# Delta of a gated scan: dot products on VectorE and a broadcast through DRAM, in place of eight matmuls a group

**Trace summary.** How to read it: one execution, slowest core, us unless ns; L and a number is a source line. 1 busy time by engine, 2 the same in 40 slices (tenths; PEclk the granted TensorE clock), 3 DMA queues, 4 the chain that set the end, 5 groups by cost and what they waited for, 6 DMA issues and landing times.

```text
span 4996.4 us, 62773 instructions; the slowest of 8 cores (4986.1 to 4996.4 us)
## 1 busy us (share of the span) xinstructions
PE 4924.0 (99%) x22976; PEld 2238.9 (45%) x22976; DVE 1819.4 (36%) x2906; ACT 1082.1 (22%) x1646; POOL 125.5 (3%) x241
## 2 busy tenths in 40 slices
PE   7999999999999999999999999999999999999989
PEld 3444444444444444444444444444444444444434
DVE  6243341433415344152441524424244342433311
ACT  3222213222122211213112131121312203222111
POOL 0111110000000000000000000000000000000000
PEclk9999999999999999999999999999999999999999
DMA  9989999988774856658576565665656556565553
GB/s 249 174 144 191 163 175 223 182 224 210 195 191 134 214 141 174 177 145 203 144 167 173 149 198 144 181 164 161 192 145 186 160 160 194 144 185 144 160 153 117
DMA packets 373496, 865.63 MB, mean 173 GB/s; under 512 B 184528, under 2 KB 184656, under 8 KB 368848
## 3 DMA queue, kind: packets, MB, share of 16 engines
q1 hardware_dynamic: 178560, 697.48, 47.0%
q0 software_dynamic: 34128, 124.27, 15.8%
q10 hardware_dynamic: 160512, 39.87, 6.5%
HBM read 868.32 MB, written 77.59 MB: 189 GB/s over the span
## 4 chain that ended last, share of the span: by engine, by line
PE 97%; DMA 1%; DVE 0%; issue 0%; ACTq 0%; ACT 0%; SPq 0%; DVEq 0%; POOL 0%; POOLq 0%
PE ps L303 62%; PE ps L443 30%; PE ps L406 4%; DMA X<-x_in 1%; DMA BT<-HID 1%; PE ps L314 0%; ACTq L582 0%; DMA W<-w_G 0%; DVE BN L678 0%; ACTq L587 0%; ACT BT L570 0%; DVE HID L702 0%; DVE TMP L696 0%; SPq L239 0%; DVE GTGG L741 0%
## 5 line engine op out<-in xcount | busy, mean ns | idle before, releaser
L303 PE MATMUL ps<-BT,W 128*128 128x512 bf16 x10240 | 2220.5, 380 | 25.2 <-DMA BT<-HID 23.2
L443 PE MATMUL ps<-W,HID 128*128 128x512 bf16 x7168 | 1555.2, 379 | 3.7 <-ACT HID L598 2.5
L303 PEld LDWEIGHTS ps<-BT,W 128*128 128x128 bf16 x10240 | 1002.6, 98 | 1237.0 <-issue 33.0
L443 PEld LDWEIGHTS ps<-W,HID 128*128 128x128 bf16 x7168 | 701.1, 98 | 849.0 <-issue 5.1
L832 DVE SCALAR_TENSOR_TENSOR HID<-ps,FS 128x512 bf16<-128x512 f32 x384 | 263.7, 691 | 865.2 <-PE ps L303 828.4
L303 PE MATMUL ps<-GTGG,W 128*128 128x512 bf16 x2048 | 448.7, 381 | 7.6 <-DVE GTGG L741 3.3
L598 ACT ACTIVATE HID<-ps,CBM 128x512 bf16<-128x512 f32 x512 | 343.3, 690 | 494.5 <-PE ps L303 462.8
L619 ACT ACTIVATE FS<-ps 128x512 f32<-128x512 f32 x384 | 227.1, 597 | 969.8 <-PE ps L303 969.6
L303 PE MATMUL ps<-XT,W 128*128 128x512 bf16 x1920 | 419.3, 380 | 1.4 <-ACT XT L525 1.4
L819 DVE TENSOR_TENSOR X<-X,ps 128x512 f32<-128x512 f32 x128 | 82.2, 683 | 769.1 <-PE ps L443 769.1
L303 PEld LDWEIGHTS ps<-GTGG,W 128*128 128x128 bf16 x2048 | 200.9, 98 | 251.8 <-issue 12.9
(11 more groups left out here) (76 smaller groups left out, 1551.2 us busy)
## 6 DMA issues: line engine op xcount, KB each, us to landing
W<-s_M SPq DMA_DIRECT2D x407, 512.0 KB, 4.3
W<-s_F SPq DMA_DIRECT2D x304, 512.0 KB, 4.1
W<-s_FD SPq DMA_DIRECT2D x152, 512.0 KB, 4.3
W<-s_G SPq DMA_DIRECT2D x120, 512.0 KB, 7.3
W<-w_M POOLq DMA_DIRECT2D x105, 512.0 KB, 13.4
W<-w_F POOLq DMA_DIRECT2D x80, 512.0 KB, 7.2
y_out<-X SPq DMA_DIRECT2D x16, 2048.0 KB, 11.6
W<-s_S SPq DMA_DIRECT2D x60, 512.0 KB, 4.9
```

Of the source, the lines that this page charges most:

```text
L303: ins = t.matmul(ps[bank][:, :], w[:, c0 + k * P:c0 + (k + 1) * P], rhs[:, k * G:(k + 1) * G], start=(k == 0), stop=(k == KD - 1))
L443: ins = t.matmul(ps[i % 8][:, :], HID[:, k * G + tau * P:k * G + (tau + 1) * P], w[:, 512 * kk:512 * (kk + 1)], start=(k == 0), stop=(k == ...
```

**Timings so far.**

- time, median of 2 runs: 4994.28 us (4991.18 to 4997.39)
- the profiled execution, its own time: 4997.99 us
- its span on the slowest core: 4996.4 us
- PE (TensorE matmul) busy: 4924.0 us, 99%
- DVE (VectorE) busy: 1819.4 us, 36%
- ACT (ScalarE) busy: 1082.1 us, 22%
- chain that ended last: PE 97%, DMA 1%
- granted TensorE clock, eight cores: 0.996 to 0.997
- DMA engines' busy share, of 40 slices: 9 tenths in nearly all of the first 9, 5 to 7 tenths in most after

**Computes.**

```python
xn = _layernorm(x, norm1_w, norm1_b)
gate, gate_gate = split(xn @ gate_w + gate_b)          # then silu of each
u  = xn * gate @ state_w + state_b
Bm = gate_gate @ state_w + state_b
delta  = softplus(mean(xn @ state_w + state_b, axis=-1, keepdims=True))
deltaA = exp(-delta)
deltaB_u = delta * Bm * u
y = scan(h = deltaA * h + deltaB_u)                    # along the sequence
x = x + y @ out_w + out_b
x = x + gelu(layernorm(x) @ mlp_w1 + mlp_b1) @ mlp_w2 + mlp_b2
```

**Change tried.** In groups 2 to 15 `delta` is computed with tokens on partitions. VectorE multiplies each normalised row tile with a row of the mean weights and sums along it (`accum_out`), one number a token, so that a group is four columns; bias, softplus and decay are made on these four columns; the eight columns (`delta` and its decay) are written to a DRAM row of 1024 numbers and read back to all partitions as `DBC` and `ABC`, now halves of one tile. Groups 0 and 1 keep the matmuls. After them, `mean_row` turns `WMB` once into a row on every partition, by eight matmuls with the identity.

```diff
+    s_delta = nc.dram_tensor("s_delta", [1, 2 * G], F32, kind="Internal").ap()
...
-        DBC = sb("DBC", G)
-        ABC = sb("ABC", G)
+        DAB = sb("DAB", 2 * G)
+        DBC, ABC = DAB[:, 0:G], DAB[:, G:2 * G]
+        DOTS = [FS[1][:, :].bitcast(BF16), FS[2][:, :].bitcast(BF16)]
+        DSUM, DPRE, DLN, DTOK = sb("DSUM", NT), sb("DPRE", NT), sb("DLN", NT), sb("DTOK", 2 * NT)
...
+            def mean_row():
+
+                for k in range(KD):
+                    ins = t.matmul(ps[6 + k // 4][:, k % 4 * P:(k % 4 + 1) * P], WMB[:, k * P:(k + 1) * P], IDB[:, :],
+                                   start=True, stop=True)
+                    if k % 4 == 3:
+                        ins.then_inc(p_wm, 1)
...
             def mlp2(g):
                 def bank_wait(i):
-                    if 0 < g < NG - 1 and i == 7:
-                        t.wait_ge(v_p0, g + 2)
+                    if g == 0 and i >= 6:
+                        t.wait_ge(v_wm, i - 5)
...
-                        if 0 < g < NG - 1 and h == 0 and jj == 0:
-                            t.wait_ge(a_g, 16 * (g + 1) + 16)
-                            delta(g + 1, XT)
+                        if g == 0 and h == 0 and jj == 0:
+                            mean_row()
...
             def evict_gate(g, groups):
                 for i in groups:
+                    if g > 1 and i == 8:
+                        ac.wait_ge(v_dot, 4 * (g - 1))
...
+            def token_delta(g):
+
+                ac.wait_ge(v_p0, g + 1)
+                ac.activation(DLN[:, :], DPRE[:, :], AF.Abs).then_inc(a_dl, 1)
+                ac.wait_ge(a_dl, 4 * g + 1)
+                ac.activation(DLN[:, :], DLN[:, :], AF.Exp, scale=-1.0).then_inc(a_dl, 1)
+                ac.wait_ge(a_dl, 4 * g + 2)
+                ac.activation(DLN[:, :], DLN[:, :], AF.Ln, bias=1.0).then_inc(a_dl, 1)
+                ac.wait_ge(v_d, g + 1)
+                ac.activation(DTOK[:, NT:2 * NT], DTOK[:, 0:NT], AF.Exp, scale=-1.0).then_inc(a_dl, 1)
+                ac.wait_ge(a_dl, 4 * g + 4)
+                ac.dma_start(out=s_delta.rearrange("o (a p) -> p (o a)", p=P), in_=DTOK[:, :],
+                             allow_slow_non_contiguous=True).then_inc(d_dout, 16)
+                ac.wait_ge(d_dout, 16 * (g - 1))
+                ac.wait_ge(v_sc, 8 * g)
+                ac.dma_start(out=DAB[:, :], in_=s_delta.broadcast_to([P, 2 * G])).then_inc(d_din, 16)
...
                 if 0 < g < NG - 1:
                     evict_gate(g + 1, range(16))
-                    delta(g + 1)
-                    decay(g + 1)
+                    token_delta(g + 1)
...
                 normalise(g, x, AG1, r[:, 4:8], N1W, N1B, hats, v_xh)
+                if g > 1:
+                    dv.wait_ge(v_h, 24 * (g - 1))
+                    dv.wait_ge(v_wm, 2)
+                    for tau in range(NT):
+                        dv.wait_ge(v_xh, 4 * g + tau + 1)
+                        if tau > 1:
+                            dv.wait_ge(v_dot, 4 * (g - 2) + tau - 1)
+                        dv.scalar_tensor_tensor(DOTS[tau % 2], hats[:, tau * D:(tau + 1) * D], 1.0, WMB[:, :], ALU.mult,
+                                                ALU.mult, accum_out=DSUM[:, tau:tau + 1]).then_inc(v_dot, 1)
+                    dv.wait_ge(v_dot, 4 * (g - 2) + 4)
+                    dv.tensor_scalar(DPRE[:, :], DSUM[:, :], DB[:, 1:2], None, ALU.add).then_inc(v_p0, 1)
...
+            def token_delta(g):
+                dv.wait_ge(a_dl, 4 * g + 3)
+                dv.scalar_tensor_tensor(DTOK[:, 0:NT], DPRE[:, :], 0.0, DLN[:, :], ALU.max, ALU.add).then_inc(v_d, 1)
...
             def scan(g):
                 dv.wait_ge(v_d, g + 1)
                 dv.wait_ge(v_xh, 4 * g + 4)
+                if g > 1:
+                    dv.wait_ge(d_din, 16 * (g - 1))
...
+            for i in range(2):
+                dv.wait_ge(p_wm, i + 1)
+                dv.tensor_copy(WMB[:, 512 * i:512 * (i + 1)], ps[6 + i][:, :]).then_inc(v_wm, 1)
             for g in range(NG):
                 if 0 < g < NG - 1:
                     ln1(g + 1)
                     gated(g + 1)
-                    delta_in(g + 1)
-                    delta_out(g + 1)
+                    token_delta(g + 1)
```

More of the change, by code:

```diff
@@ L169, in sem @@
             return E(nc.semaphore(name))
-        p_xT, p_x2T, p_dl = sem("p_xT"), sem("p_x2T"), sem("p_dl")
+        p_xT, p_x2T, p_dl, p_wm = sem("p_xT"), sem("p_x2T"), sem("p_dl"), sem("p_wm")
+        v_wm, v_dot, d_dout, d_din = sem("v_wm"), sem("v_dot"), sem("d_dout"), sem("d_din")
         p_g, p_s, p_o, p_m1 = sem("p_g"), sem("p_s"), sem("p_o"), sem("p_m1")
@@ L543, in delta @@
             def delta(g):
-                if g >= 2:
-                    ac.wait_ge(v_h, 24 * (g - 1))
                 ac.wait_ge(v_p0, g + 1)
@@ L764, in scan @@
                                             ALU.add, ALU.mult).then_inc(v_u, 1)
-                    if c == 0:
+                    if c == 0 and g < 2:
                         dv.wait_ge(a_dl, 4 * g + 4)
```

**Estimate beforehand.** TensorE, busy 4924.0 of 4996.4 us, was taken to set the end. Its saving of 24.2 - 0.7 = 23.5 us, less a little for the early groups' weight stream, gave 4971 us, range 4964 to 4983.

**Effect.** Slower: a run takes 0.82% more time than it did.

The changed kernel is slower: the ratio to the kernel before is 1.0082, with a 95% interval of 1.0066 to 1.0098. The medians behind it are 5036.1 us (seven runs, 5029.3 to 5056.4) against 4996.3 us (eight runs, 4991.2 to 5003.6). In some executions of any of these kernels the cores of one die run at a lower granted clock; the medians here are of the other executions, and where single cores are named they are undisturbed ones.

The account below looks back on a forecast made before the run.

Parts of the forecast that it names:

- What TensorE saves: Groups 2 to 15 on TensorE: eight matmuls fewer each, 24.2 us, less 0.7 for eight added once: 23.5 us.
- What VectorE and ScalarE get: VectorE: dot products of 5.1 us a group where it sat idle 50.0 us; ScalarE: softplus on four columns, not 512.
- The way through DRAM: Write and broadcast start about where the old decay ran; 53.66 us before anything waits; 4-byte write unpriced, broadcast 512 KB.
- Early groups: Early groups, DMA engines nearly full: the weight stream takes a little off TensorE's saving; no separate size given.
- The way to a slower kernel: DRAM way of 80 us: late scans, state matmuls wait 8 us in fourteen groups, 112 us; about 5083 us, 1.8% slower.

**Why the prediction was wrong.**

The main cause: each of groups 2 to 15 writes 4 KB to DRAM as 1024 pieces of 4 bytes. While that write is under way the other transfers are slowed: in a stretch of group 5 the sixteen DMA engines were 0.61 busy for 48 GB/s, against 0.49 for 136 GB/s before, and a packet of the weight loads took about 0.74 us in place of 0.21 (an estimate from the queues' shares). In groups 2 to 4, where the engines were full already, what comes behind the write is late: TensorE got 57.2 us of new waits there. With the write alone, without the broadcast, the kernel took 5039.6 us and had the whole loss; with the broadcast alone 4978.0; with neither 4971.3, and with the same bytes in 128 pieces of 32 bytes 4977.7, against 4993.6 to 4996.3 of the kernel before.

- **What TensorE saves: right.** Fourteen times 1.73 us less 0.7 for the eight new matmuls, 23.5 us, was forecast. With neither transfer the kernel gained a ratio of 0.9949 (0.9929 to 0.9968), 22.6 us between the medians. The new matmuls took 0.6 us.
- **What VectorE and ScalarE get: right.** The dot products were put at 1276 ns and took 1218, and VectorE still waited 638.5 us in all ahead of the multiplication behind them.
- **The way through DRAM: the step that failed.** The delta and its decay go to DRAM and back by a write and a broadcast. The forecast gave them the 53.66 us in which ScalarE had stood idle, "that much time the way through DRAM has before anything waits". It asked how long the way takes, and not what it takes from others. It said that no row prices a write of 4-byte pieces, and then left that price out of the sum. The time was as allowed in most groups, 23.6 us for the write and 11.0 for the broadcast in the median, and nearly so in groups 2 to 4 (43.5 and 16.7); in group 3, with 49.3 us for the write, the scans began 5.8 us late, and TensorE lost 0.5 us by that. The loss came by another way. The sixteen engines are shared, and beside the write the weight loads lose an estimate of 10.6 us of all of them a group (from a stretch of group 5, 24.3 us long, and taken to hold in groups 2 to 4 too, where the engines' busy share is 9 tenths in most slices). From 480 to 1500 us the loads of `state_w` landed after 26.0 us in place of 6.5; the transposes of the first block's normalised output, which ScalarE issues (in group 2 some 25 us after the write had landed), held it for 20.6 and 24.8 us in one issue in groups 2 and 3, and for 26.5 us in two in group 4, against at most 4.7 us for one before; ScalarE's copies of the scans' results, which stand behind them in its order, held the next scans, and the scans held the PSUM banks that the `state` matmuls wait for.
- **Early groups: the place and the sign right, the size far off.** The forecast lessened the saving by "a little for the weight stream in the early groups, where the DMA engines are nearly full". That is the place of the whole loss, 57.2 us of waits. With the change from group 5 on alone, four of five runs took 4976.4 to 4980.3 us.
- **The way to a slower kernel: half right.** The forecast's strongest rival had scans that start late and state matmuls that wait for banks, but from a way through DRAM of 80 us, in all fourteen groups, for 112 us. The scans started in time or nearly so; they were stopped after their second, in three groups, and TensorE waited 15.7, 18.7 and 22.3 us there.

The Trainium skill bears on it in two places. "DMA: Bandwidth & Descriptors", section "Rules for kernel authors", says that a strided last dimension lowers to one descriptor per element and should be made contiguous; the trace agrees, since the kernel with 32-byte pieces shows 12,544 packets less in all, 896 for each of fourteen writes, and takes 4977.7 us where the kernel without the write, with the broadcast alone, takes 4978.0. The same page's section "Issuing engines are not separate DMA queues" says that transfers of all engines run on the same 16 DMA engines; the trace agrees, since a write of ScalarE's queue slowed loads of SyncE's from 4.9 to 15.0 us.

That the write sets the loss off is shown by the runs. The link is seen in the traces in part. In the runs with the loss the loads of `state_w` and the transposes took 20.7 to 26.0 us to land from 480 to 1500 us, in all runs without it 5.7 to 9.2. The engines were full in the same place of the kernel before as well (1.06 of busy share from 573.6 to 597.9 us), but there ScalarE's queue had 49.9% of their time during the four transposes; during the issue that held ScalarE for 20.6 us in group 2 it had 6.7%, and POOL's queue, which loads the float weights, 87.6%. Its loads issued from 562 to 587 us landed after 24.2 us in place of 8.1: the transposes ran into weight loads that had piled up. In group 4 this is not the whole account: there ScalarE's queue had 70.3% in the 26.5 us of its two issues.

What stays open: why a write in small pieces makes the packets of other queues slower, and whether the number, the size or the order of the pieces does it. Transposes from another engine's queue, which would leave ScalarE free, were not tried.

**What to carry to other kernels.**

Price a transfer by the pieces it is cut into and by how full the DMA engines are where it runs, not by its bytes and not only by the slack of its own landing: a 4 KB write that itself landed nearly in time cost 68 us a run (5039.6 with the write alone, 4971.3 without), where the change was to save 24. Where a small tile has to go through DRAM, lay it out so that each partition's numbers are neighbours (128 pieces of 32 bytes landed in 1.5 us against 23.6 for 1024 of 4). And look at what else stands in the issuing engine's order: an issue that blocks there holds all compute behind it.

**What the runs showed of the hardware.**

- An issue can cost an engine far more than a microsecond. The issue of a DMA transpose held ScalarE for 1.28 us in the median and for up to 24.8 us where the DMA engines were full of other queues' loads; full engines alone did not do it (the same transposes took at most 4.7 us in the kernel before). In the views this appears as idle time of ScalarE put down to "issue", and as a link ACTq in the chain.
- After a pause of TensorE its clock is lower for a while. In the 24.3 us from 575 us on, ahead of the wait in group 2, the granted clock was 1.00; from 615 to 640 us, right after 15.74 us of standing, it averaged 0.88 (1.00 is 2.4 GHz, and part of this stretch ran at 1.2). It was 1.00 again from 640 to 700 us. The sixteen matmuls right behind the three long waits ran at a mean granted clock of 0.53, 0.67 and 0.72 and took 6.56, 5.29 and 4.89 us, where sixteen took 3.50 at 1.00 (64 in 13.98 us); this is most of the 7.4 us by which the matmuls of `state` grew.
- A write in small pieces slows other queues more than its own packets show. In 24.3 us of group 5 the packets of the 4-byte write took 2.2% of the sixteen engines' time, while 312 packets of weight loads took 59.0%; before the change 903 such packets took 49.1%.
